# Masked query, weighted middle layer and widened reciprocals leave VectorE; a new order with a place for each thread of each tile

## The chip, the cores and the metric

The kernel runs on one core of a Trainium2 chip. A core has five engines with queues of their own: TensorE (PE in the rows, its weight loads PEld), VectorE (DVE), ScalarE (ACT), GpSimd (POOL) and SyncE (SP), the last of which here issues DMAs. Each engine takes its instructions strictly in the order written; between engines they wait on semaphores. SBUF is the on-chip memory of 128 partitions, PSUM the accumulator memory in eight banks, into which TensorE writes. The metric is the time of one execution on the device, in microseconds; lower is better.

## The reference

Four sequences of 256 tokens, 256 wide (1024 tokens in all), go through four sublayers, each `x = x + f(layernorm(x))`. Cut to what matters:

```python
# 1: cross attention, 16 heads of 16, over ctx of the same batch entry, masked
q, k, v = proj(hs, Wq, bq), proj(at, Wk, bk), proj(at, Wv, bv)
scores = clip(where(attend, clip(q @ k.T / 4, -50, 50), -10000), -50, 50)
delta = rs * ((softmax(scores) @ v) @ Wo.T + bo)
x1 = x + (delta - mu) / sqrt(var + eps) * ln_gamma + ln_beta
# 2: mixture of 8 experts, top 2, low-rank adapters on shared w1, w3, w2
h1, h3 = xf @ w1.T + xf @ A1.T @ B1.T * 2, xf @ w3.T + xf @ A3.T @ B3.T * 2
out += we * ((silu(h1) * h3) @ w2.T + ... @ A2.T @ B2.T * 2)
# 3: cross attention over all 1024 context tokens; q, k, v and the
#    probabilities rounded to 8 bits with a scale each
attn = fq_unsigned(softmax(fq(q) @ fq(k).T)); out = (attn @ fq(v)) @ Wp + bp
# 4: feed-forward of 1024 with ternary weights and 8-bit activations
h = silu(bit_linear(x, w_gate)) * bit_linear(x, w_up)
h = weight * (h * rsqrt(mean(h * h) + 1e-6))
y = bit_linear(h, w_down)
```

## The kernel before

The 1024 tokens are cut into 8 tiles of 128, which stay in SBUF (`xs`). Every tile runs through four threads, one per sublayer: `a_` (first attention), `b_` (experts), `c_` (second attention, 16 heads) and `d_` (ternary layers). Each thread is cut into steps with names, such as `a_q` (TensorE projects the query into bank `fB`; VectorE masks it), `a_s0` to `a_s3` (TensorE forms scores, ScalarE takes exponentials, GpSimd clips them), `a_pv0` and `a_pv1` (values), `a_den` and `a_sp` (denominators and their spreading by a matmul), `b_g0` to `b_g5` (gate blocks), `c_sc`, `c_mx`, `c_ex`, `c_tn`, `c_pv` (per head: TensorE scores, VectorE maximum, ScalarE exponential, DMA transpose, TensorE values), `d_gu0`, `d_gu1` (gate and up), `d_hr` (the middle layer times its weight, its maximum and its squares). `p_` steps are the prelude, once per run: keys and values of both attentions, and the ternary weights.

The work of an engine stands in the order that a table of numbers gives. `STEPS` gives each step a number per engine, `TURN = 32` is added per tile, `ONCE` numbers the prelude, and `order` sorts them. The numbers only sort; they are no times of the chip. Four tiles are thus in flight at once, each in another thread. Waits on semaphores hold data and buffers together. The PSUM banks of the `a_` and `d_` threads are the same (`fA`, `fB`): a step takes a bank (`take`) and waits until the last reader of what stood in it is done (`give`). Bank `fC` belongs to the `b_` thread, `s0` and `s1` (two banks each) to the scores of `c_`, `ob` to its values.

What the change touches, in the lines of the profile: on VectorE the statistics of all 8 tiles at the start (L700 to L706), `q(k)` (L788, two instructions over both masks), `den(k)` (L795, and L797, which widens 16 reciprocals to 512 columns), `xq(k)` (L904, L905) and `hmaxed(k)` (L920, the product with the layer's weight over 1024 columns; L921 its maximum); on GpSimd `xn1(k)` (L437 to L451: inverses of all tiles, then the tile's normalization into `xn`); on ScalarE the loads and their semaphores (L571). The loads of SyncE come first of all: the keys' weights, the contexts, then x in two pieces. Order of the start: TensorE has six prelude steps before `a_T1` of tile 0 (the transpose of its normalized rows) and two, `p_v1_3` and `p_k1_1`, between its scores.

## Time and profile before

| | |
|---|---|
| median of 3 runs | 590.1 us (589.3 to 591.4) |
| the profiled execution | 593.8 us |
| its span, first to last instruction | 592.0 us |
| TensorE busy | 475.1 us (80%), mean granted clock 0.869 |
| VectorE busy | 411.5 us (70%) |
| ScalarE busy | 277.2 us (47%) |
| GpSimd busy | 185.3 us (31%) |
| chain that ended last | TensorE 64%, VectorE 14%, ScalarE 9% |

Busy shares are means over a start of some 24 us with the loads, a stretch in which the first tiles enter, a middle in which every tile repeats the last one's pattern (two neighbouring tiles take 54.00 and 54.01 us), and an end in which the last tiles run out. So the rows below are cut by stretch. In the rows the names of buffers are cut short: `arena_d` holds the buffers of the `d_` thread (its product `hu`, its weighted product `hr`), `e` is `e0`, `s` is either of `s0` and `s1`. The granted clock is a share of 2.4 GHz; 0.50 is 1.2 GHz.

### The profile page before, as it was taken

Reading aid. Unit: us, or ns where it says so; the run is one execution under the profiler, and the core shown is the slowest. Engines: PE = TensorE matmul, PEld = TensorE weight load, DVE = VectorE, ACT = ScalarE, POOL = GpSimd, SP = SyncE. Lnnn points to the kernel's source line nnn. Section 1 sums busy time; section 2 is a strip of 40 time slices with the busy share of each in tenths; the row PEclk is TensorE's granted clock in tenths of the full one; section 3 lists DMA queues with packets and bytes.
Section 4 is the critical chain, followed back from the end, with each engine's and each line's share of the span. In section 5 each row is a group of like instructions: output and inputs, shape, how many; then the busy total and the mean of one; then the engine's idle time right before and its main releaser. Section 6 shows DMA issues by size and latency. Waiting matters only on the chain.

```text
span 592.0 us, 9223 instructions
## 1 busy us (share of the span) xinstructions
PE 475.1 (80%) x3342; PEld 290.5 (49%) x3350; DVE 411.5 (70%) x933; ACT 277.2 (47%) x479; POOL 185.3 (31%) x286
## 2 busy tenths in 40 slices
PE   3889786779879988998898989889988889577431
PEld 1546564546545655565465556555654455122200
DVE  0724977116674788879878987778789887878432
ACT  0321222124645555746664675547466565556200
POOL 1324205132736063605332542424142131210111
PEclk9989997769787999999999999789989899655555
DMA  8810131301464344355444645444535664775501
GB/s 309 331 37 1 37 71 35 143 18 37 75 138 90 66 83 83 80 115 95 90 90 81 114 89 90 78 80 90 106 70 106 109 111 82 139 124 106 99 4 27
DMA packets 169580, 55.16 MB, mean 93 GB/s; under 512 B 165696, under 2 KB 167104, under 8 KB 168896
## 3 DMA queue, kind: packets, MB, share of 16 engines
q1 hardware_dynamic: 168672, 53.31, 43.4%
q10 hardware_dynamic: 864, 1.26, 0.6%
q8 instruction: 27, 0.44, 0.3%
q14 instruction: 17, 0.14, 0.1%
HBM read 12.61 MB, written 1.05 MB: 23 GB/s over the span
## 4 chain that ended last, share of the span: by engine, by line
PE 64%; DVE 14%; ACT 9%; issue 5%; POOL 4%; DMA 3%; SPq 0%; POOLq 0%; DVEq 0%; ACTq 0%
PE fC L1172 8%; PE s L1240 7%; PE fC L1175 6%; PE fAB L1077 5%; PE s L976 5%; PE fC L1200 4%; PE fC L1209 4%; PE fAB L976 4%; PE ob L1256 3%; DVE mx L877 3%; ACT arena_c L650 3%; PE fAB L1094 3%; ACT e L619 3%; PE fAB L1123 2%; PE fAB L1286 2%
## 5 line engine op out<-in xcount | busy, mean ns | idle before, releaser
L650 ACT ACTIVATE arena_c<-s,nb,qsc 128x1024 uint16<-128x1024 f32 x128 | 153.7, 1201 | 31.3 <-DVE nb L878 29.8
L877 DVE TENSOR_REDUCE mx<-s 128x1 f32<-128x1024 f32 x128 | 156.0, 1218 | 17.8 <-PE s L1240 16.7
L1240 PE MATMUL s<-k1t,qiT 64*128 64x512 bf16 x256 | 80.0, 422 | 25.3 <-ACT arena_c L650 25.3
L461 POOL TENSOR_SCALAR e<-e,ehi 128x1024 f32<-128x1024 f32 x32 | 39.6, 1239 | 56.0 <-ACT e L619 55.4
L631 ACT ACTIVATE arena_b<-fC 128x256 f32<-128x256 f32 (+1 forms) x48 | 17.5, 365 | 78.6 <-PE fC L1175 77.9
L1175 PE MATMUL fC<-b,arena_b 128*128 128x256 f32 (+1 forms) x192 | 49.2, 380 | 5.5 <-DVE arena_b L846 5.5
L1256 PEld LDWEIGHTS ob<-v1i,arena_c 128*128 128x128 f16 x1024 | 35.5, 98 | 30.6 <-issue 24.9
L1172 PE MATMUL fC<-w,xT 128*128 128x512 f32 (+1 forms) x96 | 48.5, 632 | 0.8 <-ACT arena_b L585 0.6
L1175 PEld LDWEIGHTS fC<-b,arena_b 128*128 128x128 f32 x192 | 34.6, 194 | 29.1 <-DVE arena_b L846 14.2
L619 ACT ACTIVATE e<-fAB 128x1024 f32<-128x1024 f32 x32 | 32.7, 1023 | 31.8 <-PE fAB L1077 31.8
L1077 PE MATMUL fAB<-qbd,k0all 32*128 32x256 f32 x256 | 38.4, 417 | 11.2 <-ACT e L619 9.2
L1256 PE MATMUL ob<-v1i,arena_c 128*128 128x16 f16 x1024 | 40.5, 171 | 2.6 <-DMA arena_c<-arena_c 2.0
L845 DVE SCALAR_TENSOR_TENSOR arena_b<-arena_b,fC 128x256 f32<-128x256 f32 (+1 forms) x48 | 19.1, 397 | 31.1 <-ACT arena_b L631 30.9
L1240 PEld LDWEIGHTS s<-k1t,qiT 64*128 64x128 bf16 x256 | 13.5, 96 | 54.0 <-ACT arena_c L650 34.1
L1077 PEld LDWEIGHTS fAB<-qbd,k0all 32*128 32x128 f32 x256 | 24.3, 193 | 21.8 <-ACT e L619 13.7
L467 POOL TENSOR_TENSOR rr<-ve,mhalf 128x1 f32<-128x1 f32 x8 | 4.4, 549 | 95.2 <-DVE ve L809 95.2
L1200 PE MATMUL fC<-arena_b,w2a 128*128 128x256 f32 (+1 forms) x96 | 30.1, 467 | 0.8 <-ACT arena_b L641 0.8
L878 DVE TENSOR_SCALAR nb<-mx,qsc 128x1 f32<-128x1 f32 x128 | 27.4, 214 | 4.5
L1286 PE MATMUL fAB<-tern,arena_d 128*128 128x512 bf16 x56 | 17.8, 443 | 12.3 <-DMA arena_d<-arena_d 7.7
L1209 PE MATMUL fC<-w2a,arena_b 128*128 128x256 f32 (+1 forms) x96 | 25.3, 408 | 2.9 <-DVE arena_b L854 2.9
L661 ACT ACTIVATE arena_d<-fAB,al 128x512 f32<-128x512 f32 x16 | 11.0, 687 | 33.3 <-PE fAB L1286 33.3
L1172 PEld LDWEIGHTS fC<-w,xT 128*128 128x128 f32 x96 | 18.3, 207 | 16.3 <-issue 13.5
(203 smaller groups left out, 828.3 us busy)
## 6 DMA issues: line engine op xcount, KB each, us to landing
arena_c<-arena_c SPq DMA_TRANSPOSE x128, 3.1
w<-in_w SPq DMA_DIRECT2D x1, 1408.0 KB, 15.5
w2a<-in_w2a SPq DMA_DIRECT2D x1, 1152.0 KB, 18.3
arena_c<-in_ctxt SPq DMA_DIRECT2D x2, 512.0 KB, 7.1
arena_d<-in_wg SPq DMA_DIRECT2D x1, 1024.0 KB, 4.8
arena_d<-in_wu SPq DMA_DIRECT2D x1, 1024.0 KB, 6.9
arena_d<-in_wd SPq DMA_DIRECT2D x1, 1024.0 KB, 6.3
out_y<-xs SPq DMA_DIRECT2D x8, 128.0 KB, 1.7
```

The costliest lines, as they stand in the source:

```text
L461: pool.tensor_scalar(e0[:, kt, 2 * pr:2 * pr + 2, :], e0[:, kt, 2 * pr:2 * pr + 2, :], ehi[:, c:c + 1], EM50, ALU.min, ALU.max).then_inc(S ...
L619: act.activation(e0[:, kt, 2 * pr:2 * pr + 2, :], fAB[:, :], ACT.Exp).then_inc(S["e0"], 1)
L650: act.activation(nq[:, n % NQ, :], SB_[n % 2][:, :], ACT.Exp, scale=qsc[:, k % 2, h:h + 1], bias=nb[:, h:h + 1], accum_out=s255[:, k % 2, ...
L877: link(v.tensor_reduce(mx[:, h:h + 1], SB_[m % 2][:, :], AX.X, ALU.max, negate=True))
L976: i = mm(outs, lhs(k), rhs(k), start=(k == 0), stop=(k == KD - 1))
L1077: ins = mm((fA, fB)[i][:, m * 256:m * 256 + 256], k0all[lo:lo + 32, m, c:c + P], qbd[lo:lo + 32, m, :, :], start=True, stop=True)
L1172: mm(fC[:, 0:2 * w], xT2[:, c, :], w13[:, c, 2 * GC[j]:2 * GC[j] + 2 * w], start=(c == 0), stop=False, skip_group_check=True)
L1175: i = mm(fC[:, u * w:(u + 1) * w], usT[:, 2 * s + u, :], b13[:, 2 * GC[j] + u * w:2 * GC[j] + (u + 1) * w], start=False, stop=(s == 1), sk ...
L1200: i = mm(fC[:, 0:256], w2a2[0:WL[c], c, D:D + P], awT[0:WL[c], c, :, :], start=(c == 0), stop=(c == FC - 1))
L1209: mm(fC[:, 0:D], gT[0:WL[c], c, :], w2a2[0:WL[c], c, 0:D], start=(c == 0), stop=False)
L1240: i = mm(SB_[m % 2][:, c * 512:(c + 1) * 512], qiT[lo:lo + 64, k % 2, h // 2, :], k1t[lo:lo + 64, h // 2, c * 512:(c + 1) * 512], start=Tr ...
L1256: i = mm(ob[:, h * HD:(h + 1) * HD], nqT[:, m % NT, t, :].bitcast(F16), v1i[:, t, h * HD:(h + 1) * HD], start=(t == 0), stop=(t == KT - 1))
```

## The change

- `q` goes from VectorE to ScalarE. Where one VectorE instruction wrote a half of the query under both masks, `(x + bias) * mask`, four ScalarE instructions of 128x128 write `mask * x + bias * mask`; VectorE prepares the product `bqm` once.
- The widening of the reciprocals goes from `den` on VectorE to a new step `a_den` on GpSimd.
- The product `hu * lnw` goes to GpSimd (`weighted`, step `d_hr`); VectorE keeps its maximum. The two small steps behind `al` (`sqa`, `sqf`) go to GpSimd too, at the end of `xint`, and VectorE waits for them in `hvar`.
- The first tile of x is loaded ahead of all else on SyncE, with a semaphore of its own, and its statistics are computed alone; those of the other seven are a new step `p_st` on VectorE and on GpSimd.
- The table `cst` gets the semaphore `ld_i`; ScalarE's key bias and TensorE's first transpose wait for it alone.
- `START` gives each thread of each tile a place of its own instead of `TURN * k`, and every number of `STEPS` and `ONCE` is new.

```diff
-TURN = 32
+START = {
+    "a": (0, 36.08, 67.559, 99.337, 131.133, 163.227, 195.369, 227.288),
...
-        "a_T1": 1.066, "a_q": 4.915, "a_s0": 6.975, "a_s1": 8.281, "a_s2": 9.44, "a_s3": 12.173, "a_pv0": 13.46,
+        "a_T1": 0.075, "a_q": 0.596, "a_s0": 4.549, "a_s1": 5.626, "a_s2": 8.118, "a_s3": 11.06, "a_pv0": 13.673,
...
-    todo = [(TURN * k + at, name, k) for name, at in STEPS[engine].items() for k in range(TILES)]
+    todo = [(START[name[0]][k] + at, name, k) for name, at in STEPS[engine].items() for k in range(TILES)]
...
+            load(xs[:, 0:1, :], a["x"][:, 0:1, :], "ld_x0")
             load(wk0, a["wk0"], "ld_k0")
             for k in range(KD):
                 load(ctxT[:, k, :], a["ctxt"][:, k, :], "ld_k0")
-            load(xs[:, 0:1, :], a["x"][:, 0:1, :], "ld_x")
             load(xs[:, 1:TILES, :], a["x"][:, 1:TILES, :], "ld_x")
...
+            def inverses(lo, hi):
+                pool.wait_ge(S["varx"], 1 + (lo > 0))
+                link(pool.tensor_tensor(rsx[:, lo:hi], vex[:, lo:hi], mhalf[:, lo:hi], ALU.pow))
+                link(pool.tensor_tensor(nmx[:, lo:hi], mvx[:, lo:hi, 0], rsx[:, lo:hi], ALU.mult))
+                pool.tensor_scalar(nmx[:, lo:hi], nmx[:, lo:hi], -1.0, 1.0, ALU.mult, ALU.mult).then_inc(S["rsx1" if lo else "rsx0"], 1)
...
+            def widen(k):
+                pool.wait_ge(S["den"], k + 1)
+                pool.tensor_copy(recw[:, :, :].rearrange("p r (j d) -> p (r j) d", j=4),
+                                 rec[:, :].unsqueeze(2).to_broadcast([P, 4 * RG, VW])).then_inc(S["rec"], 1)
...
+                pool.wait_ge(S["al"], k + 1)
+                link(pool.tensor_tensor(sqa[:, :], al[:, 0:1], al[:, 1:2], ALU.mult))
+                pool.tensor_scalar(sqf[:, :], sqa[:, :], sqa[:, 0:1], 1.0 / F1, ALU.mult, ALU.mult).then_inc(S["sqf"], 1)
+
+            def weighted(k):
+                pool.wait_ge(S["hu"], 2 * k + 2)
+                if k == 0:
+                    pool.wait_ge(S["ld_lnw"], 16)
+                pool.tensor_tensor(hr, hu, lnw[:, :], ALU.mult).then_inc(S["hr"], 1)
...
+            def q(k):
+                act.wait_ge(S["p_qT"], k + 1)
+                if k == 0:
+                    act.wait_ge(S["bqm"], KD)
+                for m in range(KD):
+                    for c in range(2):
+                        act.activation(qbd[:, m, c, :], fB[:, m * P:(m + 1) * P], ACT.Identity, scale=headmask[:, c:c + 1],
+                                       bias=bqm[:, m, c:c + 1]).then_inc(S["qbd"], 1)
...
-            def q(k):
-                dve.wait_ge(S["p_qT"], k + 1)
-                for m in range(KD):
-                    v.scalar_tensor_tensor(
-                        qbd[:, m, :, :], fB[:, m * P:(m + 1) * P].unsqueeze(1).to_broadcast([P, 2, P]),
-                        colb[:, 0, m:m + 1], headmask.unsqueeze(2).to_broadcast([P, 2, P]),
-                        ALU.add, ALU.mult).then_inc(S["qbd"], 1)
...
             def hmaxed(k):
-                dve.wait_ge(S["hu"], 2 * k + 2)
-                if k == 0:
-                    dve.wait_ge(S["ld_lnw"], 16)
-                link(v.tensor_tensor(hr, hu, lnw[:, :], ALU.mult))
+                dve.wait_ge(S["hr"], k + 1)
                 link(v.tensor_reduce(hmax[:, :], hr, AX.X, ALU.max, apply_absolute_value=True))
```

**TensorE, the middle.** From `a_T1` of tile 4 on, before. `fAB<-cst,xn` is `a_T1`, `fAB<-tern,arena_d` a half of gate and up, `s0`, `s1` a score block of the second attention, `fAB<-xTa,wq0` the query projection `a_q`, `fC<-wq1,xT3` the query of another tile's second attention, `fAB<-qbd,k0all` a score block of the first attention, `ob` second-attention values:

```order
L981 MATMUL fAB<-cst,xn 128x128 x2
L1286 MATMUL fAB<-tern,arena_d 128x512 x4
L1240 MATMUL s1<-k1t,qiT 128x512 x2
L981 MATMUL fC<-cst,xn3 128x128 x2
L976 MATMUL fAB<-xTa,wq0 128x128 x4
L1256 MATMUL ob<-v1i,arena_c 128x16 x16
L1224 MATMUL fC<-wq1,xT3 128x256 x2
L1225 MATMUL fC<-w2a2,quarter 128x256
L1077 MATMUL fAB<-qbd,k0all 128x256 x4
L1240 MATMUL s0<-k1t,qiT 128x512 x2
L1240 MATMUL s1<-k1t,qiT 128x512 x2
L1077 MATMUL fAB<-qbd,k0all 128x256 x4
```

After:

```order
L1017 MATMUL fAB<-cst,xn 128x128 x2
L1012 MATMUL fAB<-xTa,wq0 128x128 x4
L1292 MATMUL ob<-v1i,arena_c 128x16 x16
L1276 MATMUL s0<-k1t,qiT 128x512 x2
L1322 MATMUL fAB<-tern,arena_d 128x512 x4
L1276 MATMUL s1<-k1t,qiT 128x512 x2
L1017 MATMUL fC<-cst,xn3 128x128 x2
L1292 MATMUL ob<-v1i,arena_c 128x16 x16
L1113 MATMUL fAB<-qbd,k0all 128x256 x4
L1260 MATMUL fC<-wq1,xT3 128x256 x2
L1261 MATMUL fC<-w2a2,quarter 128x256
L1113 MATMUL fAB<-qbd,k0all 128x256 x4
```

The query projection moved from behind the second half of gate and up to ahead of it; the other tile's query moved between the first two score blocks of the first attention, and one more step of values and the transpose into `fC` stand ahead of them.

**GpSimd, the middle.** Before, from the normalization `xn3` of the expert thread on; `e0` are clips of the first attention, `qf` and `qst` the rounding of the second attention's query, `arena_d` at the end the rounding of the middle layer:

```order
L431 TENSOR_SCALAR xn3<-xs,brstd,bnmr 128x256
L495 TENSOR_TENSOR xs<-xs,rowb 128x256
L499 TENSOR_SCALAR qf<-qf 128x256
L504 TENSOR_SCALAR qst<-qf 128x16x48
L461 TENSOR_SCALAR e0<-e0,ehi 128x1024 x2
L515 TENSOR_TENSOR hrs<-hve,mhalf 128x1
L461 TENSOR_SCALAR e0<-e0,ehi 128x1024 x2
L519 TENSOR_SCALAR arena_d<-arena_d,hfr 128x1024
L520 TENSOR_SCALAR arena_d<-arena_d 128x1024
```

After:

```order
L442 TENSOR_SCALAR xn3<-xs,brstd,bnmr 128x256
L517 TENSOR_TENSOR xs<-xs,rowb 128x256
L542 TENSOR_TENSOR arena_d<-arena_d,lnw 128x1024
L478 TENSOR_SCALAR e0<-e0,ehi 128x1024 x2
L521 TENSOR_SCALAR qf<-qf 128x256
L526 TENSOR_SCALAR qst<-qf 128x16x48
L546 TENSOR_TENSOR hrs<-hve,mhalf 128x1
L550 TENSOR_SCALAR arena_d<-arena_d,hfr 128x1024
L551 TENSOR_SCALAR arena_d<-arena_d 128x1024
L478 TENSOR_SCALAR e0<-e0,ehi 128x1024 x2
L489 COPY recw<-rec 128x512
```

The product with `lnw` stands ahead of two clips and of the query's rounding; the rounding of the middle layer stands ahead of the other two clips, and the widening into `recw` behind them.

**GpSimd, the start.** Before, its first work on x:

```order
L437 TENSOR_TENSOR rsx<-vex,mhalf 128x8
L438 TENSOR_TENSOR nmx<-mvx,rsx 128x8
L439 TENSOR_SCALAR nmx<-nmx 128x8
L444 TENSOR_SCALAR xn<-xs,rsx,nmx 128x256
L450 COPY vcur<-v0all 128x32x16
L451 TENSOR_TENSOR xs<-xs,rowb 128x256
L461 TENSOR_SCALAR e0<-e0,ehi 128x1024 x4
```

After:

```order
L447 TENSOR_TENSOR rsx<-vex,mhalf 128x7
L448 TENSOR_TENSOR nmx<-mvx,rsx 128x7
L449 TENSOR_SCALAR nmx<-nmx 128x7
L447 TENSOR_TENSOR rsx<-vex,mhalf 128x1
L448 TENSOR_TENSOR nmx<-mvx,rsx 128x1
L449 TENSOR_SCALAR nmx<-nmx 128x1
L458 TENSOR_SCALAR xn<-xs,rsx,nmx 128x256
L467 COPY vcur<-v0all 128x32x16
L468 TENSOR_TENSOR xs<-xs,rowb 128x256
L478 TENSOR_SCALAR e0<-e0,ehi 128x1024 x2
```

The inverses of seven tiles stand ahead of those of tile 0 and of its normalization `xn`. On TensorE `p_v1_3` and `p_k1_1`, which stood between the scores of tile 0, now stand ahead of its `a_T1`; `p_k0_1` and `p_k0_2`, which stood behind its denominators, now stand ahead of its first and its third score block.

## Rows read from the trace of the kernel before

**Rows 1.** Busy time in stretches: us, then engines with instructions, PEclk, DMA share, GB/s.

```profile
287.40:341.41 54.01, 49.02 (x406) 31.11 (x407) 45.47 (x106) 32.92 (x59) 20.50 (x33) 1.00 0.51 93
341.41:399.30 57.89, 53.37 (x406) 33.73 (x407) 45.65 (x106) 32.89 (x59) 19.84 (x32) 0.91 0.47 86
114.19:174.00 59.81, 51.11 (x298) 32.78 (x297) 30.98 (x76) 26.09 (x44) 22.26 (x26) 0.79 0.30 62
174.00:233.40 59.40, 52.70 (x404) 31.93 (x404) 44.62 (x102) 32.99 (x59) 27.23 (x40) 0.94 0.43 82
506.00:554.00 48.00, 30.01 (x201) 10.36 (x202) 39.12 (x72) 27.67 (x44) 7.68 (x11) 0.52 0.64 118
```

**Rows 2.** Waits of TensorE, 287.40 to 341.41: total us, times, longest.

```profile
PE fAB L976 <- DVE arena_d L913: 2.0, 2, 1.0
PE s L1240 <- ACT arena_c L650: 1.4, 2, 0.9
PE fAB L1077 <- ACT e L619: 1.1, 2, 0.7
```

**Rows 3.** Instructions in order of time, TensorE: start, us, what, idle before.

```profile
292.17 1.13 PE L1077 MATMUL fAB<-qbd,k0all 32*128 32x256 f32 x8 [0.67 <-ACT e L619]
...
341.41 1.13 PE L976 MATMUL fAB<-xTa,wq 128*128 128x128 f32 x8 [0.98 <-DVE arena_d L913]
...
342.78 1.11 PE L1224 MATMUL fC<-wq,xT 128*128 128x256 f32 x4
```

**Rows 4.** Groups by shape, ScalarE: count, busy us, mean ns, idle before.

```profile
L650 ACT ACTIVATE arena_c<-s,nb,qsc 128x1024 uint16<-128x1024 f32 x128 | 153.7, 1201 | 31.3 <-DVE nb L878 29.8 <-DMA arena_c<-arena_c 0.4
L619 ACT ACTIVATE e<-fAB 128x1024 f32<-128x1024 f32 x32 | 32.7, 1023 | 31.8 <-PE fAB L1077 31.8
```

**Rows 5.** In order of time, ScalarE.

```profile
327.51 0.38 ACT L640 ACTIVATE arena_b<-fC 128x256 f32<-128x256 f32 x1
327.78 0.37 ACT L641 ACTIVATE arena_b<-fC 64x256 f32<-64x256 f32 x1
```

**Rows 6.** Groups by shape, VectorE.

```profile
L877 DVE TENSOR_REDUCE mx<-s 128x1 f32<-128x1024 f32 x128 | 156.0, 1218 | 17.8 <-PE s L1240 16.7 <-DVE sqf L905 0.2
...
L920 DVE TENSOR_TENSOR arena_d<-arena_d,lnw 128x1024 f32<-128x1024 f32 x8 | 9.7, 1217 | 0.0
L788 DVE SCALAR_TENSOR_TENSOR qbd<-fAB,cst 128x256 f32<-128x256 f32 x16 | 7.0, 479 | 6.7 <-PE fAB L976 6.6
...
L797 DVE COPY recw<-rec 128x512 f32<-128x512 f32 x8 | 3.4, 427 | 0.3
...
L905 DVE TENSOR_SCALAR sqf<-sqa 128x1 f32<-128x1 f32 x8 | 1.7, 214 | 0.3
```

**Rows 7.** Groups by shape, GpSimd.

```profile
L485 POOL TENSOR_TENSOR arena_b<-arena_b 128x256 f32<-128x256 f32 x16 | 12.0, 753 | 1.7 <-ACT arena_b L638 1.7
...
L488 POOL TENSOR_TENSOR arena_b<-arena_b 128x128 f32<-128x128 f32 x8 | 3.6, 449 | 0.0
...
L450 POOL COPY vcur<-v0all 128x512 f32<-128x512 f32 x4 | 2.9, 722 | 0.0
```

**Rows 8.** The instructions of line 854: ns, least, median, most.

```profile
L854 DVE TENSOR_TENSOR arena_b<-arena_b x8: 291/292/2116, 106.4 to 492.5; 128x128 f32<-128x128 f32 x8
```

**Rows 9.** In order of time, all engines, at 164.7 us.

```profile
164.72 2.12 DVE L854 TENSOR_TENSOR arena_b<-arena_b 128x128 f32<-128x128 f32 x1
164.74 1.96 POOL L546 TENSOR_SCALAR arena_d<-arena_d,wrs 128x2048 f32<-128x2048 f32 x1
```

**Rows 10.** The chain that ended last, in its end: start, us, what.

```profile
577.64 1.23 DVE arena_d L920
```

**Rows 11.** In order of time, TensorE, the start.

```profile
18.49 5.31 PE L976 MATMUL s<-arena_c,arena_b 128*128 128x512 f32 x12
...
23.64 0.38 PE L981 MATMUL fAB<-cst,xn 128*128 128x128 f32 x2
...
30.33 3.58 PE L976 MATMUL s<-arena_c,arena_b 128*128 128x512 f32 x4
```

97 lines of the change are left out of this document (52 added, 45 removed), and 70 rows, old and new, of tables (ONCE, START, STEPS).

## The prediction

> **What bounds the kernel now.** I read the stretches first, tile by tile, cut where TensorE computes a tile's query. A tile takes 54.0 us in the undisturbed middle and TensorE is busy for 49.0 of them, with its clock granted in full (2.4 GHz); VectorE is busy for 45.5 [rows 1]. So TensorE sets the period and stands idle for 5.0 us per tile. That idle time, with what the clock does to the 49.0, is all that a change off TensorE can win in the middle; nothing removes TensorE work. Then I read who ends TensorE's waits: in a tile VectorE's gate product for 2.0 us, ScalarE's exponentials of the second attention for 1.4 and those of the first for 1.1 [rows 2]. The three largest single waits are seen in order of time: the query projection waits 0.98 us for the product that frees bank fB, and the second score block of the first attention 0.67 us for the first exponential [rows 3]. The end is different: from 506 to 554 us VectorE is busy for 39.1 of 48, TensorE for 30.0 at half clock [rows 1], and after that one tile runs alone, a chain in which every instruction counts.
>
> The profiled execution took 593.8 us (span 592.0 and 1.8 around it), the three timed runs 590.1 in the median. I work out differences on the trace and take them off 590.1.
>
> **Masked query to ScalarE.** VectorE loses two instructions of 479 ns per tile [rows 6]. ScalarE gets four of 128x128, each with a pointer for scale and one for bias. The trace has none of that shape. A 128x1024 exponential with both pointers takes 1201 ns, one with none 1023, so two pointers cost 178 ns [rows 4]; a plain 128x256 copy takes 0.38 us [rows 5]. Width costs (1.023 - 0.38)/768 columns, 0.84 ns each, so 128 columns with pointers: 0.38 - 0.107 + 0.178 = 0.45 us. Two neighbours of 0.38 and 0.37 us start 0.27 apart [rows 5], so about 0.10 overlaps. Four take between 4 x 0.27 = 1.1 and 4 x 0.45 = 1.8 us; I take 1.5, since these four also follow one another. From projection to scores the link grows from 0.9 to 1.5 us. What hides it is the new order: eight steps now stand between the projection and the first scores, and the projection itself comes ahead of the second half of the gate matmuls, not behind it. So the 0.98 us wait for fB goes. What is late next is the same product one step on: the first scores need both banks that the gate and up matmuls now hold, and these pass a tanh and two products (about 2.1 us, where TensorE has 1.5 us of other work). I count a new wait of 0.65 for the 0.98.
>
> **Widened reciprocals to GpSimd.** VectorE loses 427 ns per tile [rows 6]. GpSimd's nearest is its copy of the same 128x512 at 722 ns on average [rows 7]; with the hop between engines the link grows by 0.2 to 0.5 us. In tiles 1 to 7 the fifth gate block stands between the two matmuls concerned, so nothing; in tile 0 nothing stands there: +0.3.
>
> **Weighted middle layer to GpSimd.** VectorE loses 1217 ns, one small step of 214 ns and its like ahead of it, 1.6 us in all [rows 6]. GpSimd's products of two tensors take 753 ns for 256 columns and 449 for 128 [rows 7], 2.4 ns a column, so 1024 columns take 0.449 + 896 x 2.4 ns = 2.6 us; at the rate of its 512-column copy it would be 1.4. I take 2.5, since its own kind of instruction is nearest. In the middle VectorE meanwhile has two score maxima of 1218 ns [rows 6] and the quantization of a query between them to do, over 3 us with their small steps, so it is hidden. Behind it on GpSimd stand two clips of the first attention, needed only after two gate blocks. For the last tile nothing hides it: the product is a link of the chain there [rows 10], so +1.3 (from 0 to +1.4).
>
> A product on GpSimd can also hold VectorE. In one place of this trace it does: VectorE's 128x128 product of two SBUF tensors, 0.29 us in the median of eight [rows 8], took 2.12 us where GpSimd's 128x2048 pass began with it and took 1.96; it ended just after that [rows 9]. The Trainium skill (SBUF — State Buffer, "SBUF: two separate sides") says the two share one port pair as an exclusive lock, held for a whole instruction against VectorE operations with two SBUF inputs or in a two-port mode. By that rule the change speaks both ways: VectorE's own two-input product of 1.2 us leaves the lock, and GpSimd holds it twice as long. What VectorE does in that time reads its large operand from PSUM, which rule and row leave alone, and so I count nothing; a rival below prices the other case.
>
> **The order.** All engines get a new order, and each thread of each tile its own place. In the middle (the order of TensorE above): between first and second score block of a tile now stands the query projection of the other tile (the 1.11 us piece and one more) [rows 3], which covers the 1.02 us exponential: 0.67 gone. Between second and third now two second-attention blocks: 0.4 gone. Two gate blocks stand between the value matmuls and the denominators, which ends a small wait. ScalarE's transpose copy, behind which an exponential of the second attention stood, moved behind that exponential: most of 1.4 us [rows 2], I take 1.0. With 0.3 of the bank fB and about 0.6 of small ones these are 3.0 of 5.0. Against it: the up-projection may now wait for its transposed input, since fewer matmuls (some 1.4 us) stand ahead of it, 0.5; ScalarE carries 1.5 us more per tile, which makes some exponential late, 0.5; and what I can't see, 0.5. Net -1.5 per tile, between 0 and -3.5. Six periods like that lie between 114 and 452 us: **-9.0**.
>
> **The start.** Two prelude steps of TensorE now stand ahead of tile 0. The first took 3.58 us for four pieces of 512 columns, behind tile 0's first scores, where twelve such pieces ahead of tile 0 took 5.31, 0.44 each [rows 11]; there it will take 1.8, and the second, as many columns, 1.9. So tile 0 starts 3.7 us later, and its later matmuls have that much less between them. The first tile of x loaded apart wins nothing: GpSimd's first step is now the inverses of the other seven tiles, so tile 0's normalization waits for all of x as before. TensorE took it up at 23.64 us [rows 11] and now comes to it at about 27; the seven tiles' statistics (seven in place of eight, behind one more VectorE step) let GpSimd end near 25, so this costs nothing either. Inside tile 0 the prelude steps gone from between its links expose about 3 us of normalization. Up to tile 1: work done earlier and the later start cancel, +3 exposed, -1.5 of old waits gone: **+1.5** (from -2 to +5). Up to tile 2 VectorE's key work moves out of the way of tile 1: **-1.5** (from -4 to +2).
>
> **The end.** From 452 to 554 us VectorE is near its limit. Tiles 5 and 6 each take 1.6 us off it there; I take a little over half: **-2.0** (from 0 to -3.3). The last tile: **+1.2**, most of the 1.3.
>
> Sum: 1.5 - 1.5 - 9.0 - 2.0 + 1.2 = -9.8, so **580.3 us**.
>
> **Rivals.**
> 1. The clock stays up (15%). In two tiles TensorE is busy for 53.4 and 52.7 us instead of 49.0 with the same 404 to 406 matmuls, at a mean granted clock of 0.91 and 0.94, and a third, from 114 to 174 us, stands at 0.79 [rows 1]: part of the time it runs at 1.2 GHz. If fewer gaps leave the clock up there, 4.4 + 3.7 and some 2 of the third, or 10 us, come on top: **570**. Against it: new gaps appear elsewhere. The Trainium skill (TensorE: Matmul & The Clock Gate, "Part 1: The HAM clock gate") has activity release the throttle; by that rule the forecast's shorter gaps would bring this case along, and the sum would be 570.
> 2. Nothing is won (12%). VectorE was idle for 8.5 us per tile already, so its 3.0 us less is only more idle time; the waits change their names. Then the ends alone count, 1.5 - 1.5 + 1.2: **590**, give or take 2.
> 3. ScalarE becomes what is waited for (15%), the slower case. The four instructions stand behind an exponential of 1.2 us and ahead of the tanh that frees the banks. If that chain is late by one exponential and one maximum, TensorE waits 2.5 us at the first scores of every tile in place of 0.65; with it most of the other gains are lost, since the order has no slack there. Net +0.5 per tile, +3, with the start at its bad end (+5) and the last tile: about **598**. It decides from 2 us more of waiting per tile. For it: those links have no spare time by my count. Against: ScalarE is busy for only 33 of 54 us.
> 4. The port (8%): GpSimd's 2.5 us hold VectorE in each tile and half of it lands: 8 x 1.2 = 10 us, **590**.
> The forecast has 50%, from 574 to 586. Range: from **570** to **593**; it leaves out most of rival 3 and what lies below 570. A measurement of this kernel tells 0.3% (1.8 us) from no change. Faster by more than that: the forecast, rival 1 and a part of 2 and 4, 0.73; within it 0.10; slower 0.17.
>
> **What would show it.** Right: the middle period falls to about 52.5 us with 49.0 of TensorE's work; the wait at the query projection for the gate product is gone; a ScalarE group of 32 instructions near 0.45 us; GpSimd's product near 2.5 us x8; no wait of TensorE for the widened reciprocals but in tile 0; VectorE's 128x128 product still near 0.29. Wrong: a middle period of 54 or more, first scores waiting over 1.5 us, or tile 2's query later than 116 us.

## The result and the profile after

The changed kernel takes **608.1 us** (median of 4 runs, 603.7 to 611.5), the kernel before beside it 589.7 (587.8 to 591.4): 1.031 times the time, 95% interval 1.023 to 1.038. I had forecast 580.3 and a range up to 593. The profiled execution of after took 608.8 us, its span is 607.0, so it is 15.0 us longer than before's 592.0. For each version below stand the median of all its runs and a ratio to the kernel before that leaves out runs over 1.5% above the fastest of the same kernel, so the two can differ a little.

To see where the 15.0 us come from I cut both traces at a matmul group that each tile has once, the output projection of its first attention (`fAB<-wo,cT`, step `a_dl`; cutting at the query, as in [rows 1], is less good, since the new order moves the query itself ahead). The columns of the window view: the stretch, its length, then per engine busy time and count, the granted clock, the DMA share, GB/s. The cuts are the projections of tiles 0, 1, 2, 3, 4 and 7. Before:

```profile
0.00:48.27 48.27, 32.53 (x174) 19.70 (x175) 17.49 (x48) 10.26 (x13) 10.54 (x19) 0.93 0.58 207
48.27:86.31 38.04, 32.43 (x212) 23.00 (x211) 28.57 (x62) 8.84 (x15) 11.34 (x17) 1.00 0.22 42
86.31:145.45 59.14, 46.58 (x235) 30.48 (x234) 25.77 (x63) 15.48 (x28) 18.45 (x26) 0.77 0.19 55
145.45:205.34 59.89, 52.61 (x389) 33.29 (x389) 39.72 (x90) 33.93 (x58) 26.72 (x32) 0.86 0.46 92
205.34:260.39 55.05, 49.56 (x411) 31.15 (x409) 46.63 (x106) 33.04 (x59) 24.28 (x35) 1.00 0.46 91
260.39:426.29 165.90, 151.41 (x1222) 95.94 (x1221) 136.57 (x316) 98.73 (x175) 60.27 (x97) 0.97 0.49 90
426.29:592.00 165.71, 110.03 (x722) 56.98 (x722) 116.80 (x252) 76.96 (x134) 33.73 (x60) 0.72 0.49 89
```

And after:

```profile
0.00:52.45 52.45, 36.66 (x187) 21.96 (x187) 18.18 (x50) 12.57 (x18) 15.74 (x26) 0.93 0.52 191
52.45:101.95 49.50, 39.82 (x207) 28.16 (x207) 23.27 (x54) 10.49 (x20) 11.01 (x15) 0.80 0.11 22
101.95:162.04 60.09, 47.20 (x236) 30.52 (x236) 30.68 (x74) 19.58 (x35) 24.95 (x29) 0.80 0.25 66
162.04:221.67 59.63, 50.43 (x388) 32.43 (x389) 40.72 (x82) 33.23 (x59) 27.47 (x33) 0.94 0.50 93
221.67:277.02 55.35, 50.45 (x409) 31.92 (x408) 44.12 (x100) 34.30 (x62) 22.98 (x37) 1.00 0.53 88
277.02:441.01 163.99, 150.93 (x1218) 95.42 (x1217) 130.99 (x298) 102.74 (x186) 67.81 (x109) 1.00 0.51 91
441.01:607.00 165.99, 109.67 (x712) 56.01 (x712) 111.35 (x235) 74.89 (x131) 44.88 (x72) 0.71 0.48 88
```

From tile 1 on, one gate block more (`b_g4`, about 2.5 us) stands ahead of this projection in the new order, and that much less behind it. With it taken out, after is later by 16.6 - 2.5 = **14.1 us at tile 2's projection**, gains 1.9 from there to tile 7's (279.0 for 280.8), and loses 2.5 + 0.3 = 2.8 at the end. Sum 15.0. So nearly the whole loss is made in the first 162 us. There TensorE is busy for 123.7 us after and 111.5 before, idle for 38.4 and 33.9: the idle time is the smaller part of the loss, and most of it is nearly the same work at a lower granted clock. The 4.2 us by which after is behind at tile 0's projection say little: versions with the old start reach it anywhere from 48.3 to 56.5 us.

Part of what happens there is seen in TensorE's order of time, after, from tile 0's output projection on (start, us, engine, line, operation, shapes, count, idle time ahead and what ended it):

```profile
52.45 3.75 PE L1159 MATMUL fAB<-wo,cT 128*128 128x256 f32 x8 [0.83 <-issue]
55.99 3.20 PE L1012 MATMUL s<-arena_c 128*128 128x256 f32 x8
63.20 0.69 PE L1017 MATMUL fAB<-cst,xn 128*128 128x128 f32 x2 [4.01 <-POOL xn L442]
```

The same eight matmuls of L1159 take 2.06 us in a version with the clock up (below). Before had two more prelude pieces behind this projection and no such gap; after did them earlier, one between tile 0's scores and one behind them, and waits 4.01 us for tile 0's normalization.

In the middle the waits that I wanted to be rid of are gone. [rows 2] has them; here are waits of after in its tile from 298 to 353 us (line, what ended the wait, us, times, longest):

```profile
PE fC L1227 <- DVE arena_b L887: 0.8, 1, 0.8
PE fAB L1012 <- ACT xTa L616: 0.8, 2, 0.5
PE fC L1208 <- ACT arena_b L616: 0.6, 1, 0.6
PE fAB L1322 <- DVE arena_b L872: 0.6, 1, 0.6
PE fC L1245 <- DVE arena_b L895: 0.5, 1, 0.5
PE fAB L1322 <- ACT qbd L659: 0.3, 1, 0.3
```

but as many small ones stand in their place, and the period is 55.07 us where [rows 1] has 54.01, at full clock both times:

```profile
298.13:353.20 55.07, 50.32 (x399) 31.64 (x399) 44.31 (x100) 34.14 (x63) 22.97 (x37) 1.00 0.52 88
```

VectorE is 1.2 us lighter, and TensorE is "busy" for 50.3 us with the matmuls that took 49.0. That part is not settled: the ends of matmuls are modelled, and more and shorter waits among them may add up to it.

Two of the small waits lead to VectorE's products L872 and L895. Its rows there, and GpSimd's beside them:

```profile
344.52 0.53 DVE L865 TENSOR_TENSOR dm<-top 128x1 f32<-128x1 f32 x1
345.23 0.51 DVE L867 TENSOR_TENSOR oh<-cst,topi 128x16 f32<-128x16 f32 x1
345.78 0.37 DVE L870 TENSOR_TENSOR oh<-oh 128x8 f32<-128x8 f32 x1
347.31 1.17 DVE L895 TENSOR_TENSOR arena_b<-arena_b 128x128 f32<-128x128 f32 x1
```
```profile
344.30 1.41 POOL L507 TENSOR_TENSOR arena_b<-arena_b 128x256 f32<-128x256 f32 x2
345.67 0.46 POOL L510 TENSOR_TENSOR arena_b<-arena_b 128x128 f32<-128x128 f32 x1
347.60 0.72 POOL L468 TENSOR_TENSOR xs<-xs,rowb 128x256 f32<-128x256 f32 x1
```

In tile 0 `dm` and the two `oh` take 0.16 to 0.17 us; here each ends within 0.03 us of a GpSimd instruction, and L895 (0.29 in [rows 8]) ends 0.16 us after L468. The new order has put GpSimd's three group sums (L507 twice, L510) in one row exactly beside `dm` and `oh`. By these rows the trace agrees with the exclusive lock of the Trainium skill (SBUF — State Buffer, "SBUF: two separate sides"), even for an operand of one element per partition. GpSimd's long product, by contrast, holds nobody:

```profile
302.94 2.35 POOL L542 TENSOR_TENSOR arena_d<-arena_d,lnw 128x1024 f32<-128x1024 f32 x1 [1.72 <-DVE arena_d L951]
302.77 1.22 DVE L918 TENSOR_REDUCE mx<-s 128x1 f32<-128x1024 f32 x1
```

VectorE's maximum out of PSUM took its usual 1.22 us beside it.

### The profile page after: what moved, and what is told of

Same layout as the page of the kernel before. It is cut to its first block, busy times and chain, and to the rows that moved or that the text cites. A ratio compares the mean times of both kernels' runs of the same rounds, so it can differ in the third digit from the quotient of the medians.

```text
span 607.0 us, 9255 instructions
## 1 busy us (share of the span) xinstructions
PE 485.2 (80%) x3350; PEld 296.4 (49%) x3350; DVE 399.3 (66%) x889; ACT 287.8 (47%) x511; POOL 214.8 (35%) x321
## 4 chain that ended last, share of the span: by engine, by line
PE 56%; DVE 23%; ACT 6%; DMA 5%; issue 5%; POOL 4%; SPq 0%; POOLq 0%; DVEq 0%; ACTq 0%
PE fC L1208 7%; DVE mx L918 7%; PE s L1012 6%; PE fC L1211 6%; PE fAB L1113 6%; PE s L1276 5%; PE fC L1245 4%; PE fAB L1012 3%; PE fAB L1159 3%; PE fAB L1130 2%; PE ob L1292 2%; DMA arena_c<-arena_c 2%; DMA arena_d<-arena_d 2%; DVE arena_b L887 2%; ACT arena_c L690 1%
## 5 line engine op out<-in xcount | busy, mean ns | idle before, releaser
L1276 PE MATMUL s<-k1t,qiT 64*128 64x512 bf16 x256 | 80.3, 418 | 18.1 <-ACT arena_c L690 18.0
L1292 PEld LDWEIGHTS ob<-v1i,arena_c 128*128 128x128 f16 x1024 | 38.6, 98 | 29.0 <-issue 15.1
L478 POOL TENSOR_SCALAR e<-e,ehi 128x1024 f32<-128x1024 f32 x32 | 36.5, 1143 | 43.5 <-ACT e L650 42.6
L1113 PE MATMUL fAB<-qbd,k0all 32*128 32x256 f32 x256 | 41.0, 441 | 6.1 <-ACT e L650 3.6
L1292 PE MATMUL ob<-v1i,arena_c 128*128 128x16 f16 x1024 | 42.2, 171 | 4.0 <-DMA arena_c<-arena_c 3.8
L650 ACT ACTIVATE e<-fAB 128x1024 f32<-128x1024 f32 x32 | 32.7, 1022 | 18.2 <-PE fAB L1113 17.6
L1322 PE MATMUL fAB<-tern,arena_d 128*128 128x512 bf16 x64 | 20.6, 442 | 11.8 <-DMA arena_d<-arena_d 7.3
L542 POOL TENSOR_TENSOR arena_d<-arena_d,lnw 128x1024 f32<-128x1024 f32 x8 | 18.8, 2348 | 29.4 <-DVE arena_d L951 29.4
L489 POOL COPY recw<-rec 128x512 f32<-128x512 f32 x8 | 4.9, 612 | 67.7 <-DVE rec L839 67.7
```

Of the source, the lines that this page charges most:

```text
L478: pool.tensor_scalar(e0[:, kt, 2 * pr:2 * pr + 2, :], e0[:, kt, 2 * pr:2 * pr + 2, :], ehi[:, c:c + 1], EM50, ALU.min, ALU.max).then_inc(S ...
L650: act.activation(e0[:, kt, 2 * pr:2 * pr + 2, :], fAB[:, :], ACT.Exp).then_inc(S["e0"], 1)
L1113: ins = mm((fA, fB)[i][:, m * 256:m * 256 + 256], k0all[lo:lo + 32, m, c:c + P], qbd[lo:lo + 32, m, :, :], start=True, stop=True)
L1276: i = mm(SB_[m % 2][:, c * 512:(c + 1) * 512], qiT[lo:lo + 64, k % 2, h // 2, :], k1t[lo:lo + 64, h // 2, c * 512:(c + 1) * 512], start=Tr ...
L1292: i = mm(ob[:, h * HD:(h + 1) * HD], nqT[:, m % NT, t, :].bitcast(F16), v1i[:, t, h * HD:(h + 1) * HD], start=(t == 0), stop=(t == KT - 1))
```

## The experiments

Two theories stood at first: **the order** costs it (its start above all), or **the moved operations** do (GpSimd's product through the lock or its queue, ScalarE's four instructions). The ratios below are against the kernel before on the same chip, with the 95% interval in brackets.

**1. The two halves apart.** `n_ops_b_order`: changed code, numbers of before.

```diff
-    "a": (0, 36.08, 67.559, 99.337, 131.133, 163.227, 195.369, 227.288),
+    "a": (0, 32, 64, 96, 128, 160, 192, 224),
...
+        "d_gu0": 126.795, "d_gu1": 131.325, "d_hr": 138.595, "a_q": 6.9,
...
+        "d_d2": 104.15, "d_xq": 105.507, "d_hv": 124.518, "d_hq": 129.243, "a_den": 4.6, "d_hr": 119.5,
...
+        "p_vq1": 57.854, "p_am0": 71.436, "p_am1": 88.601, "p_am2": 95.258, "p_st": -200.0,
...
+        "p_tnc1": 93.915, "p_wp": 94.789, "p_tna2": 94.822, "p_tnb2": 103.464, "p_tnc2": 108.393, "p_st": -20.0,
```

> The changed code in the order of before: ScalarE masks the query, GpSimd widens the reciprocals and forms the weighted product, x loaded apart, but the numbers of before (a_q on ScalarE between the eleventh and twelfth exponential, the product on GpSimd ahead of its first clip). Theory 'the order costs it': the operations moved are worth nothing or a little, 585 to 592 us. Rival 'the moved operations cost it' (GpSimd's product holds VectorE, ScalarE's four instructions are late): 600 or more.

Measured 602.2 us, ratio 1.018 (1.014 to 1.021), as the rival said: the operations cost something too, in this order. The fourth combination, the code of before in the whole new order, was not measured.

Next comes `old_start_64`, the new order with the old start:

```diff
+    head = [(name, k) for at, name, k in ranked((START0, STEPS0, ONCE0), engine) if at < 64]
+    return head + [(name, k) for _, name, k in ranked((START, STEPS, ONCE), engine) if (name, k) not in head]
```

(The tables with 0 are the first kernel's here.)

> The changed code; steps whose number in the table of before lies under 64 (prelude, the first attention of tiles 0 and 1, the experts of tile 0 up to their products) stand in the order of before, all others in that of after. Theory 'the start costs most' (tile 1's query 9.4 us late): query of tile 1 back at 61 to 63 us, end at 598 to 601. Rival 'later tiles catch it up anyway, the loss is the d thread and the tail': the query of tile 1 is early, the end stays at 605 to 609.

594.3 us, ratio 1.005 (1.001 to 1.008): 14 us of the 18 are gone, more than the theory asked, though tile 1's query came at 66.0 us and not at 61 to 63. Its windows with the cuts as above:

```profile
0.00:53.32 53.32, 35.64 (x174) 21.02 (x175) 16.90 (x49) 11.88 (x17) 12.01 (x23) 0.88 0.52 188
53.32:90.58 37.26, 32.56 (x212) 23.14 (x211) 27.39 (x59) 10.34 (x19) 12.54 (x18) 1.00 0.22 43
90.58:147.29 56.71, 44.46 (x245) 29.32 (x243) 26.79 (x70) 20.28 (x37) 22.65 (x29) 0.88 0.23 61
260.56:424.54 163.98, 149.78 (x1213) 95.44 (x1217) 130.99 (x298) 102.63 (x186) 67.57 (x109) 1.00 0.53 91
```

Tile 0 to tile 1 takes 37.3 us at full clock instead of 49.5 at 0.80, tile 2's projection comes at 147.3 instead of 162.0 and tile 3's at 205.2 instead of 221.7 (the gate block of 2.5 us is in each of these differences); the middle is the same as in after to 0.01 us (163.98 and 163.99). The rival, that later tiles catch it up, is out. `old_tail_232` has the tables the other way round, from about tile 7's query on:

```diff
+    head = [(name, k) for at, name, k in ranked((START, STEPS, ONCE), engine) if at < 232]
+    return head + [(name, k) for _, name, k in ranked((START0, STEPS0, ONCE0), engine) if (name, k) not in head]
```

> The changed code; steps whose number in the table of after lies under 232 in the order of after, what remains (about all that follows the query of tile 7) in the order of before. Theory 'the tail's order costs 6 us of the 18': 601 to 604. Rival 'the tail is late only because the d threads reach it late': 607 to 610.

610.3 us, 1.030 (1.026 to 1.034). The tail's order is not it; here the rival was right.

This run shows something more. On every engine its instructions are those of after, in the same order, until far behind tile 3, and yet its profiled execution took another course:

```profile
53.74:97.66 43.92, 34.25 (x206) 24.53 (x206) 23.36 (x54) 10.49 (x20) 10.55 (x15) 0.92 0.13 25
97.66:154.68 57.02, 44.30 (x236) 28.93 (x236) 30.68 (x74) 19.58 (x35) 24.94 (x29) 0.85 0.27 70
154.68:222.52 67.84, 59.25 (x389) 36.64 (x389) 40.36 (x82) 33.56 (x59) 26.68 (x33) 0.77 0.44 82
```

Tile 0 to tile 1 took 43.9 us at a clock of 0.92 here and 49.5 at 0.80 in after; at tile 2's projection it was 7.4 us ahead, and at tile 3's, 222.5, it was 0.9 behind. So one cut inside the first 160 us can be off by 7 us with nothing changed. Tile 3's projection is the better mark: 221.7 and 222.5 us in these two, 205.2 with the old start.

**2. The operations one by one, in the order of before.** `s_hr` (GpSimd forms the weighted product), `s_q` (ScalarE masks the query), `s_rec` (GpSimd widens the reciprocals), `s_start` (x loaded and measured apart):

The numbers added to the tables are those of `n_ops_b_order`, the code of each part is that of the change. For `s_hr`:

```diff
+        "b_q1": 54.863, "d_d2": 104.15, "d_xq": 105.507, "d_hr": 119.5, "d_hv": 124.518, "d_hq": 129.243,
...
+                pool.tensor_tensor(hr, hu, lnw[:, :], ALU.mult).then_inc(S["hr"], 1)
...
-                link(v.tensor_tensor(hr, hu, lnw[:, :], ALU.mult))
+                dve.wait_ge(S["hr"], k + 1)
```

> The kernel before with one part of the change: the product of the middle layer with its weight on GpSimd, ahead of its first clip. Of the 10 us that all moved operations cost in the order of before, theory 'GpSimd holds VectorE' (2.35 us of GpSimd in every tile, VectorE's short products of two SBUF operands wait for it) puts most here: 597 to 600 us, middle period 55 us. Rival 'ScalarE's query': 590 to 593 here.

> The kernel before with one part of the change: four ScalarE instructions mask the query (between the eleventh and the twelfth exponential), VectorE loses its two. Theory 'ScalarE's query makes the first scores and the exponentials behind it late': 597 to 600 us, middle period 55 us, first scores waiting 0.5 us or more for it. Rival 'GpSimd holds VectorE': 590 to 593 here.

> The kernel before with one part of the change: GpSimd widens the reciprocals, ahead of its step a_dl. Both theories: 592 to 594, the link between denominators and spreading 0.2 to 0.5 us longer, and little stands between these matmuls in this order.

> The kernel before with one part of the change: the first tile of x loaded ahead of all, its statistics apart, the other seven in a step of their own (on GpSimd behind the first normalization), the constants' table with its own semaphore. The same steps, so 590 to 593; by the rival 'it is the start that makes tile 0 late in every version of the change' the query of tile 0 comes at 26.5 to 27 us in place of 24.6, and the end at 594 to 596.

| | us | ratio (95%) |
|---|---|---|
| `s_hr` | 605.1 | 1.026 (1.019 to 1.033) |
| `s_q` | 594.8 | 1.010 (1.000 to 1.020) |
| `s_rec` | 591.8 | 1.003 (1.000 to 1.007) |
| `s_start` | 592.9 | 1.002 (0.998 to 1.006) |

`s_rec` and `s_start` came out about as expected; in `s_start` tile 0's query came at 26.5 us in place of 24.6, without a later end. `s_q` lies between its two expectations, and its interval just leaves out 1.000. The product costs most, but not as my expectation had it. VectorE's rows in `s_hr`, a middle tile, and GpSimd's:

```profile
291.26 1.21 DVE L883 TENSOR_REDUCE mx<-s 128x1 f32<-128x1024 f32 x1
295.12 1.22 DVE L924 TENSOR_REDUCE hmax<-arena_d 128x1 f32<-128x1024 f32 x1 [2.40 <-POOL arena_d L517]
297.95 1.08 DVE L932 TENSOR_TENSOR hf<-hrs,sqa 128x1 f32<-128x1 f32 x1
```
```profile
291.44 0.41 POOL L499 TENSOR_SCALAR qf<-qf 128x256 f32<-128x256 f32 x1 [5.39 <-DVE qf L876]
292.73 2.36 POOL L517 TENSOR_TENSOR arena_d<-arena_d,lnw 128x1024 f32<-128x1024 f32 x1
297.91 1.12 POOL L461 TENSOR_SCALAR e<-e,ehi 128x1024 f32<-128x1024 f32 x1
```

GpSimd stood idle for 5.39 us, most of it with the product's operand ready (at 286.85 in the same tile of the next version), because its order had the next query's steps first. VectorE then waited 2.40 us, and its tiny `hf` was held 0.9 us by a clip. In this tile the lock is the small part, the place in the queue the large one. So:

**3. The product one place earlier.** `s_hr_early`:

```diff
-        "b_q1": 54.863, "d_d2": 104.15, "d_xq": 105.507, "d_hr": 119.5, "d_hv": 124.518, "d_hq": 129.243,
+        "b_q1": 54.863, "d_d2": 104.15, "d_xq": 105.507, "d_hr": 118.0, "d_hv": 124.518, "d_hq": 129.243,
```

> The kernel before with the product of the middle layer on GpSimd, as in s_hr (605 us), but one place earlier in GpSimd's order: ahead of the two steps of the third layer's query (d_hr 118.0 in place of 119.5). Theory 'the place in GpSimd's queue': there the product began 5 us after its operand was ready and VectorE stood 2.4 us for it; now 590 to 594. Rival 'GpSimd holds VectorE wherever the product stands': 602 to 605.

588.5 us, 0.997 (0.992 to 1.003): one number is worth 16.6 us. The product now starts when its operand is there, VectorE does not wait for it, `hf` takes 0.16:

```profile
286.85 2.36 POOL L517 TENSOR_TENSOR arena_d<-arena_d,lnw 128x1024 f32<-128x1024 f32 x1 [0.72 <-DVE arena_d L919]
```

The same for all moved operations, `n_ops_hr_early`:

> The changed code in the order of before, as n_ops_b_order (602 us), but with the weighted product ahead of GpSimd's two steps of the third layer's query. Theory 'it is the place in the queue': 588 to 593. Rival 'ScalarE's query and the rest cost by themselves' (s_q took 595): 595 to 599.

594.6 us, 1.010 (1.003 to 1.017), about what `s_q` took: between the two theories' numbers, and the 4 us that remain are as many as the query on ScalarE cost alone. In the changed kernel's order the product stands well (the row at 302.94 above), and taking it back, `a_hr_dve`, should do nothing:

> The changed kernel with the product of the middle layer back on VectorE, all else as it is. In the trace of after VectorE does not wait for the product in a middle tile, so theory 'its place is good in this order': 606 to 611. Rival 'the product on GpSimd is what costs': 595 to 600.

607.3 us, 1.027 (1.018 to 1.035). It does nothing, as the first theory said.

`s_hr_rec` puts the well placed product and the reciprocals on GpSimd:

> The kernel before with the weighted product (early place) and the widened reciprocals on GpSimd. Middle period 54.0 as before, since in s_hr_early it was 54.0 with VectorE 1.2 us lighter. Theory 'VectorE does not bound the middle': 587 to 591, no more than s_hr_early. Rival 'VectorE's relief adds up in the tail': 583 to 586.

595.9 us, 1.005 (1.001 to 1.010), above both expectations, though its one middle tile at full clock takes 54.00 us. Less work on VectorE wins nothing in either order: a middle tile takes 53.99 us in `s_hr_early`, with VectorE 1.2 us lighter, and 54.00 and 54.01 in before. Three middle tiles of `s_rec` at full clock:

```profile
260.75:423.06 162.31, 147.55 (x1225) 93.24 (x1221) 134.88 (x313) 98.73 (x175) 62.38 (x100) 1.00 0.49 92
```

**4. The new order without ScalarE's query.** `b_ops_old_start` is `old_start_64` with the code of before:

```diff
-        "d_hv": 133.676, "d_hq": 134.414, "d_y1": 143.12,
+        "d_hv": 133.676, "d_hq": 134.414, "d_y1": 143.12, "a_q": -3.2,
```

> The code of before (no operation moved); steps under 64 in the order of before, the others in that of after (VectorE's query mask ahead of the second gate product). Theory 'moved operations cost in the new order too': below 590, 583 to 589, middle period 53 to 54. Rival 'with the old start the order alone decides': 592 to 596 as with the changed code.

629.1 us, 1.065 (1.054 to 1.076), middle period 64.6 us at a clock of 0.84, TensorE waiting 1.8 us for VectorE's masks. Both expectations fell: with VectorE's step in this place the new order is far slower. I tried no other place for it, so this does not show what the new order is worth with the query on VectorE.

**5. GpSimd's group sums apart.** `a_gsum_apart`:

```diff
-        "a_dl": 23.745, "a_x1": 24.335, "b_rt": 36.88, "b_rw": 37.287, "b_t0": 62.528, "b_t1": 64.058, "b_t2": 66.03,
+        "a_dl": 23.745, "a_x1": 24.335, "b_rt": 36.88, "b_rw": 37.287, "b_t0": 61.5, "b_t1": 68.3, "b_t2": 69.2,
```

> The changed kernel with GpSimd's three group sums of the experts apart, as before (b_t0 ahead of d_xq, b_t1 behind the normalization, b_t2 behind b_rt), not in one row. Theory 'in a row they hold VectorE's small products of two SBUF tensors (0.88 us of one, 0.37 and 0.34 of two more per tile)': middle period down from 54.9 to 54.0, end at 602 to 605. Rival 'these holds lie beside other work': 608, period unchanged.

601.2 us, 1.011 (1.005 to 1.018), but single runs from 592 to 611. Its middle periods are 54.7, 54.5 and 54.6 us, where after has 54.6, 55.1 and 54.7; VectorE's L895 takes 0.29 in the median. The period comes down to 54.6, not to the 54.0 of the theory, so the hold costs 0.2 us per tile in the middle, not 0.9. The gain in the profiled execution is made early: tile 3's projection comes at 210.6 us in place of 221.7. Up to tile 2's projection its stretches are those of `old_tail_232` to 0.01 us (43.92 and 57.02); the next one takes 54.0 us at full clock, where the same stretch takes 67.8 at 0.77 there and 59.6 at 0.94 in after. In it TensorE waits in after for a chain that starts with `dm` and `oh`, and these stand beside two passes of GpSimd over the ternary weights:

```profile
175.03 2.31 DVE L865 TENSOR_TENSOR dm<-top 128x1 f32<-128x1 f32 x1
177.53 1.89 DVE L867 TENSOR_TENSOR oh<-cst,topi 128x16 f32<-128x16 f32 x1
175.28 2.05 POOL L570 TENSOR_SCALAR arena_d<-arena_d,wsc,wscn 128x2048 f32<-128x2048 f32 x1
177.43 1.97 POOL L577 TENSOR_SCALAR arena_d<-arena_d,wrs 128x2048 f32<-128x2048 f32 x1
181.21 1.34 PE L1245 MATMUL fC<-w2a,arena_b 128*128 128x256 f32 x3 [4.09 <-DVE arena_b L895]
```

With the sums apart `dm` takes 0.16 us and the wait is 1.89. Whether the shorter wait kept the clock up is not shown: after has the long wait too, at 0.94.

With the old start, `old_start_gsum`:

> old_start_64 (594 us) with GpSimd's group sums of the experts apart as in a_gsum_apart (601 for 608). Theory 'the two add up': 586 to 590, tiles 1 to 4 in 166 us in place of 170. Rival 'what a_gsum_apart won was the clock's chance': 592 to 596.

588.1 us, 0.997 (0.993 to 1.001, 12 runs). It is the best version of the new order and no faster than before by what can be told. It also tells more on the start: with the sums in a row the old start is worth 1.031 against 1.005, some 15 us, with the sums apart 1.011 against 0.997, some 8. The start costs in both pairs; how much depends on what else stands in the order.

**6. What in the start?** All four leave the rest of after as it is. `a_two_back` has two prelude pieces back behind tile 0's output projection, `a_v0_2_dve` one copy of VectorE behind tile 0's `a_x1`, `a_cover_back` five pieces among tile 0's links as before, and `a_start_keys` the key steps and GpSimd's `p_st` besides:

```diff
-        "p_v1_2": -26.401, "p_v1_3": -12.042, "p_k1_1": -4.196, "p_k0_1": 3.354, "p_k0_2": 5.771, "p_v0_1": 11.499,
+        "p_v1_2": -26.401, "p_v1_3": 7.0, "p_k1_1": 9.5, "p_k0_1": 19.0, "p_k0_2": 19.5, "p_v0_1": 20.5,
...
-        "p_v0_2": 21.863, "p_v0_3": 32.672, "p_k1_2": 37.65, "p_k1_3": 42.718, "p_am0": 77.446, "p_am1": 82.674,
+        "p_v0_2": 21.863, "p_v0_3": 32.672, "p_k1_2": 37.65, "p_k1_3": 41.0, "p_am0": 77.446, "p_am1": 82.674,
...
-        "p_k1a1": -6.482, "p_k1b1": -0.035, "p_v0_1": 5.219, "p_v0_2": 17.895, "p_k1c1": 23.258, "p_v0_3": 31.634,
-        "p_k1a2": 34.613, "p_k1b2": 35.36, "p_k1c2": 35.994, "p_k1a3": 49.775, "p_k1b3": 56.851, "p_k1c3": 57.821,
+        "p_k1a1": -6.482, "p_k1b1": 14.0, "p_v0_1": 18.1, "p_v0_2": 26.9, "p_k1c1": 23.258, "p_v0_3": 31.634,
+        "p_k1a2": 34.613, "p_k1b2": 35.36, "p_k1c2": 35.994, "p_k1a3": 36.5, "p_k1b3": 40.5, "p_k1c3": 42.5,
...
-        "p_st": -79.083, "p_wt": 11.266, "p_tna0": 82.95, "p_tnb0": 86.416, "p_tnc0": 89.444, "p_tna1": 99.678,
+        "p_st": -0.1, "p_wt": 11.266, "p_tna0": 82.95, "p_tnb0": 86.416, "p_tnc0": 89.444, "p_tna1": 99.678,
```

This is `a_start_keys`, but for ScalarE's three copies that go along; `a_two_back` has of it `p_k0_2` and `p_v0_1` and VectorE's `p_v0_1` at 18.1 and `p_v0_2` at 18.2, `a_v0_2_dve` that last number alone.

> The changed kernel with two prelude pieces (p_k0_2 and p_v0_1) put back behind tile 0's output projection on TensorE, and VectorE's copies of them behind tile 0's normalization; all else as in after. Theory 'cover': with them there TensorE has work during tile 0's normalization, the clock stays up, and from tile 0's to tile 1's output projection it takes 38 to 41 us in place of 49.5; end at 594 to 600. Rival 'the other places of the old start matter as much': 604 to 608.

> The changed kernel with one number changed: VectorE's step p_v0_2 stands behind tile 0's a_x1, not ahead of it. In after, VectorE waits 1.70 us there for the prelude block before it adds tile 0's result. Theory 'cover': the wait of 4.0 us falls to about 2.3, the rest stays: 603 to 607. Rival 'that copy is the cause of the gap': 596 to 600.

> The changed kernel with the prelude steps of tile 0's first attention where before had them (five on TensorE, their copies on ScalarE and VectorE): two between tile 0's scores, one ahead of its output projection, two behind it. The order from tile 1 on as in after. Theory 'cover': tile 1's output projection at 91 to 94 us in place of 102, end at 595 to 600. Rival 'it is the order of tile 1 and of tile 0's experts': 98 us or more there, end at 604 to 610.

> a_cover_back, and in addition the key piece p_k1_3 between tile 1's first scores on TensorE, VectorE's last key steps ahead of tile 1's denominators, and GpSimd's seven inverses behind tile 0's normalization, as in the old start. What is left of the new start is how tile 0's experts stand among tile 1's first attention. Theory 'all prelude work': tile 1's output projection at 92 to 95 us, tile 2's at 149 to 152, end at 594 to 600. Rival 'the experts among tile 1': tile 2's output projection at 156 us or later, end at 603 to 609.

| | us | ratio (95%) | tile 1's, 2's, 3's projection at |
|---|---|---|---|
| after | 608.1 | 1.031 (1.023 to 1.038) | 102.0, 162.0, 221.7 |
| `old_tail_232` | 610.3 | 1.030 (1.026 to 1.034) | 97.7, 154.7, 222.5 |
| `a_two_back` | 614.6 | 1.040 (1.034 to 1.047) | 100.9, 160.3, 220.0 |
| `a_v0_2_dve` | 611.6 | 1.038 (1.033 to 1.044) | 97.6, 154.6, 222.4 |
| `a_cover_back` | 609.4 | 1.031 (no interval) | 99.4, 159.2, 218.9 |
| `a_start_keys` | 604.8 | 1.018 (1.010 to 1.026) | 96.8, 153.6, 221.4 |
| `old_start_64` | 594.3 | 1.005 (1.001 to 1.008) | 90.6, 147.3, 205.2 |

(The four runs of `a_cover_back` lie at 599.5, 605.4, 613.4 and 614.4 us.)

In `a_two_back` the gap of 4.0 us is gone from the trace and the time is no better, outside both expectations. `a_v0_2_dve` is 7.4 us ahead of after at tile 2's projection and gives it back in the next tile:

```profile
154.63:222.44 67.81, 59.27 (x389) 36.65 (x390) 40.33 (x82) 33.52 (x59) 26.63 (x33) 0.77 0.41 82
```

But that is the course of `old_tail_232`, stretch for stretch, where nothing was changed in the start, so it is no effect of the copy. The same holds for `a_start_keys`: its 8.4 us at tile 2's projection are no more than `old_tail_232` has, and at tile 3's it is where after is. Its ratio is lower, but its interval and that of after overlap. So the prelude pieces, put back step by step, give no gain clear of the spread. That they cover tile 0's chain was my theory of the loss, and it is not shown.

What all these versions share, and `old_start_64` has less of, are two later waits of TensorE. One is the 4.09 us shown above, 4.07 to 4.09 in each of them; `old_start_64` has 1.30 there. The other comes once tile 0 has left its experts, 3.77 or 3.78 us in each of them and in `a_gsum_apart` too, where `old_start_64` has 1.20:

```profile
127.07 0.69 PE L1017 MATMUL fC<-cst,xn 128*128 128x128 f32 x2 [3.77 <-POOL xn L442]
123.89 1.34 POOL L440 TENSOR_TENSOR brstd<-bve,mhalf 128x1 f32<-128x1 f32 x1 [7.49 <-DVE bve L835]
123.73 0.74 DVE L817 TENSOR_SCALAR arena_d<-arena_d,vrs 128x1024 f32<-128x1024 f32 x1
```

GpSimd's first small step there takes 1.34 us, while VectorE does the prelude step `p_vq0`; in `old_start_64`, where that step does not stand beside it, it takes 0.55. Neither wait was taken out alone from the start of after, so which of them, or of the other steps of that order, costs the 14 us is open.

How much of it is clock and how much is waiting can be said: up to tile 3's projection TensorE is idle for 47.6 us in after and for 41.0 in `old_start_64`, and busy for 174.1 and 164.3. Of the 16.5 us between them 6.6 are idle time, about 2.5 the gate block, and the rest, some 7, is nearly the same work at a lower clock. The old start order has tile 1's projection at 86 to 95 us in twelve profiles; the new one, with 2.5 us more ahead of it, at 98 to 102 in four (after, `old_tail_232`, `a_hr_dve`, `a_gsum_apart`).

## Why the prediction was wrong

- **What bounds the kernel**: right, and not followed to its end. TensorE and its clock set the time. VectorE's relief is worth nothing: `s_hr_early`, `s_rec` and `s_hr_rec` stay at 588.5 to 596. Rival 2 had this mechanism (VectorE's time only becomes idle time, the waits change their names), and the middle bears it out; it did not have the loss at the start.
- **Masked query**: the price was right, 0.457 us each and 1.51 for four (I took 1.5), and the wait for the gate product at the query projection is gone. What I called free is not: the move costs about 4 us in the old order (`s_q`, 1.010, from 1.000 to 1.020), and a middle tile of that order at full clock takes 54.3 to 54.7 us with it (`n_ops_hr_early`, `s_q`) and 54.0 to 54.3 without (before, `s_rec`).
- **Widened reciprocals**: 0.61 us on GpSimd, and no difference that can be told (`s_rec`). Right; only tile 0 waits longer for them, 1.0 us for 0.9 in before, and 1.4 in `s_rec`.
- **Weighted product**: 2.35 us (I took 2.5), hidden in the middle of after as forecast, since the new order gives it a good place. Rival 4 does not hold in after: `a_hr_dve` 607.3. It turned up as something I had not priced, GpSimd's strict order: one place later it costs 16 us. In the last tile the maximum follows the product's operand by 3.15 us instead of 1.98 [rows 10], +1.17 for my +1.2:

```profile
590.78 0.69 DVE L951 TENSOR_TENSOR arena_d<-arena_d,fAB 128x512 f32<-128x512 f32 x1
593.93 1.22 DVE L956 TENSOR_REDUCE hmax<-arena_d 128x1 f32<-128x1024 f32 x1 [2.47 <-POOL arena_d L542]
```

- **VectorE's 128x128 product**, "still near 0.29" among my signs: 0.59 us in the median and 1.18 at most. Not the long product holds it, as rival 4 had it, but the steps of GpSimd that the new order put beside it; `a_gsum_apart` has 0.29 again.
- **The order, -9.0**: failed. This is the first of two steps that made the prediction wrong. The three largest waits went, as I read it out of the order, and the period did not fall: 54.7 us in the mean instead of 54.0. From tile 2's projection to tile 7's after gains 1.9 us, less than the 3.9 that the lower clock cost before in its one tile of 57.9 us: in the tiles from 277 us on after has the clock at 1.00 where before has 0.97, as rival 1 hoped, and loses it again in longer periods. I had subtracted waits one at a time and allowed 1.5 of 3.0 for new ones; all of it came back, in pieces under 0.8 us.
- **The start, +1.5 and -1.5, that is 0**: failed by 14 us, the larger error. One exposed wait was foreseen (prelude steps gone from between tile 0's links expose about 3 us of normalization; the gap measured 4.0, and after's GpSimd does the seven inverses first, as forecast). Two things in it were wrong. I let the exposed waits cancel against others, and up to tile 3's projection TensorE stands idle for 6.6 us more than with the old start, much of it in two later waits that I did not look for. And I left the clock where it was: in after it is 0.80 from tile 0's to tile 1's projection (0.92 in `old_tail_232`), where before has 1.00, and some 7 us go that way. `old_start_64` shows that this order costs 14 us here; which of its steps does is open. My sign for it ("tile 2's query later than 116 us") came at 122, but it tells little: `s_rec` has that query at 117.7 and takes 591.8 us.
- **The end, -2.0 and +1.2**: +2.8. VectorE's lighter tiles won nothing there; with the product back on VectorE this stretch took 163.2 us in place of 166.0 in one profile (`a_hr_dve`); 1.2 of the 2.8 is the last tile, the rest can't be told from the spread between executions.
- **Rival 3** (ScalarE waited for, 598) had the right sign for another reason: the first scores of after wait 0.2 us. My 0.17 for slower was too little, since I gave no rival to the start at all, the place with the widest range of mine (-2 to +5 and -4 to +2).

Sum: 14 at the start, 7 in the middle (-9.0 against -1.9) and 3.6 at the end are the 24.8 us between my -9.8 and +15.0.

## What to carry to other kernels

An order that changes how the first tiles enter can't be priced by the waits that it visibly opens. Here I foresaw one of them; the whole came to 14 us, about half of it the granted clock, and putting the prelude back piece by piece did not find it. Swap a whole part of the order first, as `old_start_64` does, and believe a single cut in a trace only once you know how far two executions of the same instructions lie apart there (7 us here). When an operation goes to an engine with a strict queue, look first at what stands ahead of it there and how long that may wait: its own duration was 2.4 us per tile, its place was worth 16 us of the kernel. And if an engine that is not the bound becomes lighter and the period stays to the hundredth, as here, stop taking work off it.

## What the runs showed of the hardware

- The granted clock in the first 220 us differs between executions of the same instructions. The three stretches from tile 0's to tile 3's projection took 49.5, 60.1 and 59.6 us at 0.80, 0.80 and 0.94 in after, and 43.9, 57.0 and 67.8 us at 0.92, 0.85 and 0.77 in `old_tail_232`, with the end of the third 0.9 us apart. Single runs of one program (`a_gsum_apart`) spread from 592 to 611 us, those of before from 586 to 597.
- VectorE's products of two SBUF operands were held beside a GpSimd instruction at every size seen: 128x1 took 0.16 us alone, 1.08 beside a clip and 2.31 beside a 128x2048 pass, 128x16 0.17 alone and up to 1.89, 128x128 0.29 and 1.17. A small step of GpSimd (128x1) took 0.55 us alone and 1.34 beside VectorE's 128x1024 passes. A maximum over 1024 columns of PSUM took 1.22 beside GpSimd's 2.35 us product, as without it.
- TensorE's modelled busy time of one tile rose from 49.0 to 50.3 us with the same matmuls at full clock, in another order. The ends of matmuls are modelled; why they differ is open.
